# Order of GpSimd's transfers in a mixture-of-experts feed-forward: four weight chunks of the next block issued inside the current one

**Profiler page.** One profiled execution on the slowest core, in us unless ns is written; L12 is line 12 of the kernel. 1 busy time (PEld: TensorE's weight loads), 2 busy tenths in 40 slices (PEclk: granted clock), 3 DMA queues, 4 the chain that ended last, 5 costly groups with the idle time before them and its releaser, 6 DMA issues. The chain is left out here.

```text
span 3727.5 us, 48537 instructions; the slowest of 8 cores (3688.1 to 3727.5 us)
## 1 busy us (share of the span) xinstructions
PE 2663.4 (71%) x16866; PEld 1577.7 (42%) x16866; DVE 1633.3 (44%) x2255; ACT 1005.8 (27%) x1342; POOL 1101.1 (30%) x1043
## 2 busy tenths in 40 slices
PE   4667667673058898898874123449999989898996
PEld 2333333331034554555442112136565656656563
DVE  4344344341645666666663455412332423332334
ACT  1333323331024344344441011012122222212120
POOL 1000000001015666666771212223222232323221
PEclk9888888886579999999996555669999999999998
DMA  7655445526135555455445996045445454545441
GB/s 171 170 132 139 144 130 142 130 91 88 19 95 144 123 150 136 119 142 142 128 116 79 202 225 164 10 136 205 170 154 201 148 196 140 185 157 187 160 156 47
DMA packets 148010, 519.23 MB, mean 139 GB/s; under 512 B 22525, under 2 KB 25325, under 8 KB 127292
## 3 DMA queue, kind: packets, MB, share of 16 engines
q0 software_dynamic: 54784, 269.98, 28.5%
q1 hardware_dynamic: 92988, 246.15, 21.8%
HBM read 492.49 MB, written 118.59 MB: 164 GB/s over the span
## 5 line engine op out<-in xcount | busy, mean ns | idle before, releaser
L344 PE MATMUL ps_sc<-G_bf_s,xT_s 128*128 128x408 bf16 x2048 | 454.9, 372 | 224.8 <-ACT xT_s L287 224.8
L1796 PE MATMUL ps_w<-tT_s,ring_w 128*128 128x256 bf16 x4864 | 562.8, 280 | 71.6 <-DMA ring_w<-w1b,idxW_s 68.7
L1796 PEld LDWEIGHTS ps_w<-tT_s,ring_w 128*128 128x128 bf16 x4864 | 485.3, 100 | 151.5 <-issue 84.3
L1810 PE MATMUL ps_o<-woS_s,hT_s 128*128 128x512 bf16 x2432 | 531.3, 379 | 0.0
L1771 ACT ACTIVATE hT_s<-ps_w,b1j_s 128x256 bf16<-128x256 f32 x608 | 288.1, 474 | 867.0 <-PE ps_w L1796 858.5
L887 PE MATMUL ps_s<-A_bf_s,xlT_s 128*128 128x400 bf16 x2048 | 392.7, 349 | 88.4 <-ACT S_s L840 84.1
L775 PE MATMUL ps_x<-P_s,xl_s 128*128 128x401 bf16 x2048 | 377.3, 337 | 15.5 <-DVE acc_s L961 10.3
L344 PEld LDWEIGHTS ps_sc<-G_bf_s,xT_s 128*128 128x128 bf16 x2048 | 198.4, 105 | 404.5 <-issue 310.1
L1810 PEld LDWEIGHTS ps_o<-woS_s,hT_s 128*128 128x128 bf16 x2432 | 235.6, 98 | 286.5 <-issue 8.5
L414 DVE TENSOR_REDUCE mtmp_s<-ps_sc 128x16 f32<-128x800 f32 x128 | 127.0, 992 | 446.5 <-PE ps_sc L346 446.5
L887 PEld LDWEIGHTS ps_s<-A_bf_s,xlT_s 128*128 128x128 bf16 x2048 | 205.6, 102 | 259.1 <-issue 133.8
(11 more groups left out here) (285 smaller groups left out, 2692.4 us busy)
## 6 DMA issues: line engine op xcount, KB each, us to landing
x_in<-x SPq DMA_DIRECT2D x128, 512.0 KB, 5.7
xi_s<-x SPq DMA_DIRECT2D x128, 512.0 KB, 4.8
xlnT<-xT_s SPq DMA_DIRECT2D x128, 256.0 KB
w1b<-w1p POOLq DMA_DIRECT2D x32, 1024.0 KB, 12.9
xlT_s<-xlnT SPq DMA_DIRECT2D x128, 256.0 KB, 4.3
y1x<-y1x_s SPq DMA_DIRECT2D x32, 514.0 KB, 11.3
xq_in<-xq SPq DMA_DIRECT2D x32, 512.0 KB
woS_s<-wof POOLq DMA_DIRECT2D x4, 2048.0 KB, 73.0
```

The source lines that it names most:

```text
L344: e.matmul(ps_sc[t % 2][:, hf, 0:408], xT[t % XT][:, k*128:(k+1)*128], G_bf[:, k, hf*408:(hf+1)*408], start=(k == 0), stop=False)
L1796: mm = e.matmul(ps_w[n % 3][:, 0:BLK], ring[c % RING][:, k, (f%4)*128:(f%4+1)*128], tT[j % 2][:, k, :], start=(k == 0), stop=(k == 7))
L1810: e.matmul(ps_o[tt][:, hf*512:(hf+1)*512], hT[j % 2][:, f, tt*128:(tt+1)*128], woS[:, f, hf*512:(hf+1)*512], start=(f == 0), stop=False)
```

**Timings so far.**

| what | value |
|---|---|
| median of 3 runs | 3728.03 us (3726.07 to 3735.7) |
| the profiled execution | 3729.17 us, span of its slowest core 3727.5 us |
| TensorE (PE) busy | 2663.4 us, 71% of the span |
| VectorE (DVE) busy | 1633.3 us, 44% |
| GpSimd (POOL) busy | 1101.1 us, 30% |
| feed-forward blocks, first hidden matmul to last | 2483.3 to 3641.1 us |
| hidden matmuls (L1796) | 4864, 562.8 us busy |
| output matmuls (L1810) | 2432, 531.3 us busy |
| weight chunk issues (L1715) | 152, 1041 ns each |

**Computes.**

```python
def _L0_ffn_ref(hidden_states, W_router, W1, b1, Wo, bo, ln_gamma, ln_beta):
    x = hidden_states.reshape(-1, H)                     # H = 1024
    expert_idx = jnp.argmax(x @ W_router, axis=-1)       # 4 experts
    h = jnp.einsum('th,ehi->tei', x, W1) + b1            # hidden width 4096
    h = jax.nn.gelu(h, approximate=False)
    intermediate = jnp.einsum('te,tei->ti', onehot(expert_idx), h)
    y = intermediate @ Wo + bo + x
    return _layer_norm(y, ln_gamma, ln_beta)

x = x + _layernorm(attention(_layernorm(x)))
x = x + _layernorm(_L0_ffn_ref(_layernorm(x), ...))
```

**Modification.** Nothing but the order of GpSimd's program changes. All four ring buffers are filled for block 0 ahead of the loop. In block j GpSimd then issues chunks 4 to 7 of block j and chunks 0 to 3 of block j+1; before, it issued chunks 0 to 7 of block j. The parts of the epilogue of block j-2 (`residual_in`, `inverse_roots`, `rows_out`) and the gather of the next rows (`rows_in`) take new places among them.

```diff
             rows_in(0)
+            for q in range(RING):
+                weights(0, q)
             for j in range(NB):
-                weights(j, 0)
-                weights(j, 1)
+                if j >= 2:
+                    residual_in(j - 2)
+                weights(j, 4)
                 if j + 1 < NB:
                     rows_in(j + 1)
                 if j >= 2:
-                    residual_in(j - 2)
-                weights(j, 2)
-                weights(j, 3)
-                if j >= 2:
                     inverse_roots(j - 2, 0)
-                weights(j, 4)
                 weights(j, 5)
+                weights(j, 6)
                 if j >= 2:
                     rows_out(j - 2, 0)
-                    inverse_roots(j - 2, 1)
-                weights(j, 6)
                 weights(j, 7)
                 if j >= 2:
+                    inverse_roots(j - 2, 1)
+                if j + 1 < NB:
+                    weights(j + 1, 0)
+                    weights(j + 1, 1)
+                if j >= 2:
                     rows_out(j - 2, 1)
+                if j + 1 < NB:
+                    weights(j + 1, 2)
+                    weights(j + 1, 3)
             for j in (NB - 2, NB - 1):
                 residual_in(j)
```

**After the run.** Slower: a run takes 1.4% more time than it did.

| | before | after |
|---|---|---|
| median, us | 3731.86 (3726.07 to 3759.38) | 3794.95 (3782.58 to 3940.07) |
| ratio | 1 | 1.0143, 95% interval 1.0072 to 1.0214 |
| profiled execution, slowest core, us | 3727.5 (core 7) | 3780.9 (core 0) |

The change made the kernel slower by about 53 us (27 to 80).

The account below looks back on a forecast made before the run. The prediction took TensorE to set the pace, stopping once per block for a weight chunk. A wait grown from 3.9 to about 6.5 us in 17 blocks adds 44 us, giving 3771 us (3748 to 3794), slower 0.87.

Parts of the forecast that it names:

- The favourable part: Hidden matmuls: tile 1's two inverse roots leave the front of chunks 6 and 7; chunk 6 had cost a 3.91 us wait.
- The issue time: GpSimd's order within a block: 4.44 us, four issues to about 9.5, then roots 7.5; chunk 5 issued about 17.0 us in.
- the wait: TensorE's stop for chunk 5, landing at 24.3 us but wanted at 17.6: grows from 3.9 to about 6.5 us.
- its one term: Longer wait for a weight chunk in blocks 2 to 18: 17 x 2.6 = 44 us.
- The rest of the sum: Chunk 6 in time, next block's early chunks never waited for, order ahead of the loop and tail: next to nothing.
- The strongest counter-case: Not slower: chunk 5 lands within some 5 us, restart costs less, waits cancel, about 3730 us; same 0.08, faster 0.05.

**Why the prediction was right, and where its sum was off.**

It forecast 3771 us (3748 to 3794), slower by 44 us, because tile 0's roots would come to stand where tile 1's had stood, one chunk earlier. The direction and the mechanism were right. The ratio of 1.0143 on the 3728.03 us that the forecast started from makes 3781 us, inside the range; the median of all four executions, 3794.95 us, lies just past its upper edge. The change of 1.43% is 53 us (27 to 80).

**The main cause.** GpSimd runs its program in order. The change put the two inverse roots of output tile 0 behind the issue of weight chunk 4, which cannot go before TensorE has used chunk 0, 4.4 us into the block, and behind three gathers for the next block. The roots take 7.5 to 7.9 us with VectorE's work between, so in the block looked at chunk 5 went out 17.06 us into the block and TensorE, which had used up the chunks before it after 18.2 us, stood still until 6.29 us after the issue: 83.6 us in 17 waits on the slowest core, against 68.7 us in 19 before, and 83.2 us against 64.8 as a mean of the eight cores. That it is the roots' place was shown by moving them alone. With tile 0's roots back in front of chunk 4 and everything else of the change kept, the waits for chunks fell to 3.5 us on average of the eight cores and the kernel took 0.9897 of the time before. With only that unfavourable move made in the kernel before, they rose to 185.2 us and it took 1.0376.

**The favourable part was real.** The prediction said the change takes tile 1's roots from in front of chunks 6 and 7. Done alone in the kernel before, that left 2.8 us of waits as a mean of the eight cores and took 0.9826 of the time. The change made this gain and lost more by what it did to tile 0.

**The issue time was sized right, the wait too long.** The prediction put the issue of chunk 5 at 4.44 us, four issues and 7.5 us, together 17.0 us; the block looked at has 17.06, but 14 of the 17 on this core have 16.7. It added loosely: four issues 1.32 us apart end at 9.7 and not 9.5, and 17.0 + 7.3 - 17.6 is 6.7 and not 6.5. From issue to restart it took 7.3 us, from one block; that block was a long one, the mean over eight cores was 6.8 us before and 6.6 us after, and the block looked at after has 6.29. TensorE, with short waits for ScalarE, wanted the chunk at 18.2 us and not 17.6. So the wait came out at 4.9 us on average and not 6.5, from 3.9 us before as forecast, and 17 blocks lose 17 us by it, not 44. By the whole waits for chunks the growth is 15 us on the slowest core of each kernel, 18 us as a mean of the eight cores, each against itself, and 24 to 35 us on the four cores of the second die (4 to 7). The page DMA: Bandwidth & Descriptors of the Trainium skill (Anatomy of one DMA) fits 2.0 us plus bytes / 436e3 per transfer, by estimate 4.4 us for 1 MB. The trace disagrees with this fit here: 6.29 us from the start of the issue to TensorE's restart, while more transfers were in flight.

**The term that was missing is TensorE's clock.** The prediction counted idle time only. The same 4864 hidden matmuls were busy for 562.8 us before and 578.2 us after, on the slowest core of each, and in a block without a wait they run at 0.110 us each, which makes 534 us. So slow matmuls cost 29 us before and 44 us after (3 us where only tile 1's roots were moved and the waits were gone). In the 3.4 us behind a restart the granted clock was 0.61; behind that it was 1.00. On another core it was 0.50 in such a stretch, the 1.2 GHz level. The page TensorE: Matmul & The Clock Gate of the Trainium skill (Part 1) describes this: an idle array is held at half clock until it has been busy again. The trace agrees, with the 0.50 beside full speed.

**How the sum closes.** The spans of the slowest cores differ by 53.4 us (3780.9 and 3727.5). Idle time ahead of hidden matmuls gives 23.7 us (15 for chunks, the rest mostly short waits for ScalarE), the slow restarts 15.4, the phases between the hidden ones 2.4, and 11.3 us come from comparing two cores: the slowest core was another one, and it began the blocks at 2494.6 instead of 2483.3 us (in the kernel before it began them at 2500.1); together 52.8. With each core against itself, as a mean of the eight, the span grew by 49.1 us: 30.4 idle in the hidden phases (about 18 of it for chunks), 11.8 slower matmuls, 5.1 in the phases between, 2.0 a later start. So the forecast of 44 us came near the outcome in part by luck: its one term was more than twice what the waits for chunks grew by on this mean, and the slower matmuls and the waits for ScalarE, which it left out, filled the gap.

**The rest of the sum held.** Chunks 6 and 7 of the block shown waited for nothing, as forecast, and the chunks of the next block that gave the change its name gained nothing that shows: with them left in place and the roots moved the waits were gone, and with only tile 1's roots moved and the chunks left as before they were gone too, and the kernel took 0.9826 of the time (0.9755 to 0.9896) against 0.9897 (0.9866 to 0.9929) with both. Whether they cost something, these overlapping intervals leave open. The three gathers in front of the roots delayed chunk 5 by about what the sum said: moved ahead of chunk 4, they let it out at 13.29 us in the block looked at, its wait was 2.58 us, and the changed kernel took 0.995 of the time before.

**The strongest counter-case**, a chunk that lands within 5 us into an empty queue, did not come: 6.29 us with chunk 6 issued right behind it, no less than 5.7 us for any late chunk on the eight cores, and restarts that cost more, not less.

**What stays open.** On the first die (cores 0 to 3), TensorE also waited for ScalarE in the hidden phase (on core 1: 23.8 us in 20 waits), and on three of its cores the phases between grew by 11 to 16 us. On core 3 the waits for chunks even fell, from 71.5 to 54.4 us, while its other waits rose by 44 us. The second die had almost none of it, so it is not needed for the main cause. Pauses of this kind stood in the two faster kernels too (tile 0's roots put back, and tile 1's roots alone moved), so their times fall short of what the vanished waits for chunks would give; what sets them off was not tried.

**What to carry to other kernels.**

On an engine that issues transfers in program order, a short computation that waits for another engine is as long as its whole round trip for every issue behind it: here 1.6 us of GpSimd's own work took 7.5 us. Put such a pair where the issues behind it have slack (under the output matmuls, or behind the last chunk), and check for each call what it now stands behind, not only what it was moved away from. Size a stop of TensorE as idle time plus the matmuls that follow at the lower clock, and read from the trace how many of the stops are followed by such a stretch.

**What was not expected of the hardware.**

The granted clock added to the losses and to the saving. Over the stretch 2520 to 3560 us (instructions on the hidden matmuls' tile; columns: stretch, its length, PE, PEld and ACT busy, PEclk, DMA share, GB/s) core 0 had 0.99 before, 0.96 after, 1.00 with tile 1's roots late in the kernel before, and 0.93 with tile 0's roots late:

```profile
2520.00:3560.00 1040.00, 496.33 (x4379) 430.31 (x4377) 259.35 (x549) 0.99 0.51 178
```

```profile
2520.00:3560.00 1040.00, 489.99 (x4115) 415.04 (x4113) 241.58 (x515) 0.96 0.48 168
```

```profile
2520.00:3560.00 1040.00, 509.33 (x4608) 450.39 (x4608) 273.25 (x576) 1.00 0.55 192
```

```profile
2520.00:3560.00 1040.00, 454.46 (x3845) 385.97 (x3844) 227.46 (x481) 0.93 0.46 157
```

The more TensorE of this core stood still for chunks in this stage (52.6, 83.6, 3.6 and 185.6 us), the lower the mean clock of the stretch, the stops included. The price in slower matmuls did not follow the length of the stops: the hidden matmuls of this core were busy 553.3, 578.2, 537.5 and 577.1 us, so with more than twice the waiting the last kernel paid no more than the change. Block by block, over all eight cores, 40 of the 136 blocks with a late chunk before took at most 0.5 us more than 28.12 us and their waits, and the others 1.4 to 3.1 us more; after, only 6 of 133 came off that lightly. So the missing term grew in large part because more of the stops, 4.9 us a block instead of 3.6 on this count, were followed by a slow stretch.
